# A group's routing work in three steps of VectorE, and its scatters two steps sooner

## The edit

Parts 1 to 7 of a group's routing are done in the route parts of steps v = 0, 1 and 2 in place of steps 0 to 4; the last group's and part 0 stay. PE counts in step v = 1, the step in whose route part VectorE makes the picks; before, it counted in step 3, the step after the picks. GpSimd's schedule of scatters begins two steps sooner.

```diff
--- before.py
+++ after.py
@@ -107,14 +107,14 @@
     if is_group(g, LAST):
         when = {0: (1, 2, 3, 4, 5, 6, 7)}
     else:
-        when = {0: (1,), 1: (2,), 2: (3,), 3: (4, 5), 4: (6, 7)}
+        when = {0: (1, 2), 1: (3, 4), 2: (5, 6, 7)}
     parts = [(g, part) for part in when.get(v, ())] if routed_group(g) else []
     return parts + ([(g + 1, FIRST_PART)] if v == R - 1 and routed_group(g + 1) else [])
 
 
 def counted(g, v):
 
-    return routed_group(g) and not is_group(g, LAST) and v == 3
+    return routed_group(g) and not is_group(g, LAST) and v == 1
 
 
 def early_table(g, v, at):
@@ -133,8 +133,8 @@
 
 def scatters_by(n):
 
-    ready = max(n - 5 - ROUTE_BASE + R, 0) // R
-    wanted = max(min(n, LAST_STEPS - 1) - 4 - ROUTE_BASE, 0) * PER_STEP + max(n - LAST_STEPS + 1, 0) * PER_LAST_STEP
+    ready = max(n - 3 - ROUTE_BASE + R, 0) // R
+    wanted = max(min(n, LAST_STEPS - 1) - 2 - ROUTE_BASE, 0) * PER_STEP + max(n - LAST_STEPS + 1, 0) * PER_LAST_STEP
     return min(ready * SCATTERS, wanted)
```

## The program it belongs to

```python
def reference(x, ...):
    h = _L0_tok_ref(x, ...)                          # (64, 121, 128)
    h = h + _L0_attn_ref(_layernorm(h), ...)
    h = h + _L0_ffn_ref(_layernorm(h), ...)
    return h

def _routing_weights(xf, Wr, br, Wgate, bgate):
    gp = softmax(xf @ Wr + br)                       # 4 groups
    # the two best groups, the second only if the running sum is <= 0.9
    mp = sp_k * act
    rn = mp / (sum(mp) + 1e-9)
    # the same for the 4 experts in each group: ern
    return (w_group[:, :, None] * w_exp * SCALE).reshape(N, E)

for e in range(16):
    out = out + tw[:, e:e+1] * ((silu(xf @ W1[e]) * (xf @ W3[e])) @ W2[e])
```

## The kernel as it stood

| | before |
|---|---|
| time, median of 3 runs | 947.02 us (946.28 to 948.98) |
| profiled execution: its own time / span | 944.89 / 943.1 us |
| PE busy | 746.1 us (79%) |
| VectorE (DVE) busy | 749.0 us (79%) |
| ScalarE (ACT) busy | 590.7 us (63%) |
| GpSimd (POOL) busy | 546.9 us (58%) |
| scatters `routed<-rows_all,slots`, L769 | 256, 1042 ns mean, 207.1 to 588.7 us |
| chain that ended last | PE 43%, DVE 25%, ACT 9%, DMA 7%, issue 7%, POOL 5% |

### One profiled run, no edit

One profiled execution on the slowest core, in us unless ns is written; L12 is line 12 of the kernel. 1 busy time (PEld: TensorE's weight loads), 2 busy tenths in 40 slices (PEclk: granted clock), 3 DMA queues, 4 the chain that ended last, 5 costly groups with the idle time before them and its releaser, 6 DMA issues.

```text
span 943.1 us, 17696 instructions
## 1 busy us (share of the span) xinstructions
PE 746.1 (79%) x4744; PEld 560.0 (59%) x4744; DVE 749.0 (79%) x2169; ACT 590.7 (63%) x1510; POOL 546.9 (58%) x614
## 2 busy tenths in 40 slices
PE   6957888878787878888622899999999999998300
PEld 2325666666566656666521678888788888886200
DVE  0458898999999999999783688888788888887386
ACT  1337998979797989897501456666565666665200
POOL 2057655127777767877777777877444545453500
PEclk9978999999999999999855899999999999999755
DMA  9878754448332323232346998778767676663199
GB/s 219 349 318 320 267 194 181 177 148 279 103 87 60 88 57 85 65 98 62 82 131 236 365 327 275 248 271 357 295 205 261 208 258 220 240 237 144 58 425 392
DMA packets 59860, 197.81 MB, mean 210 GB/s; under 512 B 13331, under 2 KB 30284, under 8 KB 52620
## 3 DMA queue, kind: packets, MB, share of 16 engines
q1 hardware_dynamic: 42556, 166.25, 49.5%
q0 software_dynamic: 17232, 30.70, 10.6%
HBM read 111.64 MB, written 81.24 MB: 205 GB/s over the span
## 4 chain that ended last, share of the span: by engine, by line
PE 43%; DVE 25%; ACT 9%; DMA 7%; issue 7%; POOL 5%; SPq 1%; DVEq 0%; POOLq 0%; ACTq 0%
DVE row_low L1176 5%; DMA resid<-planes 4%; ACT probs L1020 4%; PE scores_ps L920 4%; PE pt_ps L920 4%; PE scores_ps L921 4%; PE scores_ps L919 4%; PE pt_ps L921 3%; POOL routed L769 3%; PE pt_ps L919 3%; PE proj_ps L812 2%; PE dve_ps L812 2%; ACT v_heads L1049 2%; PE o_ps L921 2%; PE act_ps L933 2%
## 5 line engine op out<-in xcount | busy, mean ns | idle before, releaser
L769 POOL DMA_INDIRECT routed<-rows_all,slots x256 | 266.7, 1042 | 81.7 <-issue 81.7
L787 POOL DMA_INDIRECT planes<-resid,out_ids x152 | 159.1, 1046 | 40.6 <-issue 35.8
L1066 ACT ACTIVATE hid_hi<-resid 128x512 fp32r<-128x512 f32 x152 | 96.2, 633 | 111.0 <-DVE resid L1488 111.0
L1020 ACT ACTIVATE probs<-scores_ps,row_low 121x121 f32<-121x121 f32 x512 | 137.9, 408 | 1.9 <-DVE row_low L1176 1.6
L1488 DVE TENSOR_TENSOR resid<-resid,pt_ps 128x512 f32<-128x512 f32 x152 | 104.4, 687 | 38.9 <-PE pt_ps L921 30.4
L1453 DVE TENSOR_TENSOR hid_lo<-resid,hid_hi 128x512 fp32r<-128x512 f32 x152 | 105.5, 694 | 21.2 <-ACT hid_hi L1066 17.5
L1085 ACT ACTIVATE resid<-scores_ps 128x512 f32<-128x512 f32 x152 | 90.8, 598 | 34.7 <-PE scores_ps L921 33.0
L1049 ACT ACTIVATE v_heads<-act_ps,bv_heads,head_mask 128x121 f32<-128x121 f32 x256 | 101.9, 573 | 0.0
L840 PE MATMUL scores_ps<-v_heads,q_cm 64*121 64x484 f32 x256 | 70.6, 622 | 25.4 <-ACT probs L1020 25.4
L1176 DVE TENSOR_REDUCE row_low<-scores_ps 121x8 f32<-121x968 f32 x64 | 74.1, 1158 | 5.1 <-PE scores_ps L840 4.6
L865 PE MATMUL pt_ps<-ident,probs 121*121 121x121 f32 x512 | 75.7, 294 | 0.0
(11 more groups left out here) (220 smaller groups left out, 1927.0 us busy)
## 6 DMA issues: line engine op xcount, KB each, us to landing
w_slot<-halves_w SPq DMA_DIRECT2D x39, 1536.0 KB, 7.1
halves_w<-w_slot SPq DMA_DIRECT2D x14, 1536.0 KB, 6.0
rows_all<-routed SPq DMA_DIRECT2D x39, 328.0 KB, 6.8
planes<-zeros SPq DMA_DIRECT2D x12, 968.0 KB
w_raw<-expert_w SPq DMA_DIRECT2D x11, 768.0 KB, 8.4
conv_in<-planes SPq DMA_DIRECT2D x8, 968.0 KB, 13.4
resid<-planes SPq DMA_DIRECT2D x8, 968.0 KB, 18.4
routed<-pad_rows SPq DMA_DIRECT2D x16, 328.0 KB, 9.3
```

What stands on the lines that cost most here:

```text
L769: pool.indirect_dma_start(out=routed, out_offset=bass.IndirectOffsetOnAxis(ap=slots[:, g, i:i + 1], axis=0), in_=rows[:, g * R + i % R, :] ...
L787: pool.indirect_dma_start(out=planes, out_offset=bass.IndirectOffsetOnAxis(ap=out_ids[:, at, s:s + 1], axis=0), in_=y_rows[:, at, s, :], i ...
L1020: ex = nc.scalar.activation(probs[:, u % 2, h, :], scores_ps[0:SEQ, h // 4, (h % 4) * SEQ:(h % 4 + 1) * SEQ], ACT.Exp, bias=row_low[:, u % ...
L1066: nc.scalar.activation(hid_hi[:, c, :], hid[:, c % 2, :], ACT.Copy).then_inc(hid_hi_done, 1)
```

## Timing with the edit

| | before | after |
|---|---|---|
| time, median of 4 runs each | 946.65 us (944.49 to 948.98) | 967.13 us (966.53 to 967.83) |
| profiled execution: its own time / span | 944.89 / 943.1 us | 966.89 / 965.1 us |
| reduction of sequence 17 / 57 / 63 (the last) starts at | 171.25 / 418.93 / 458.13 us | 169.55 / 435.92 / 477.10 us |
| eight steps, mean of the five groups from sequence 17 to 57 | 49.54 us | 53.27 us |
| last scatter that the first tile waits for | 501.70 us | 517.79 us |

What follows compares the result with a forecast made beforehand. The prediction took VectorE to bound the attention steps and GpSimd's scatters the stretch after them. It set 12.5 us lost in the steps against 10 won by earlier scatters: 2.5 us slower, 949.5 us, range 941 to 959.

Steps and rivals of the forecast that it cites:

- The side: Whole kernel: slower, by 2.5 us; chances 0.46 slower by over 0.3%, 0.33 faster by over 0.3%, 0.21 within 0.3%.
- 1.2 to 1.8 us a group: Attention steps: bunched routing makes two more steps in eight light, each losing 0.6 to 0.9 us.
- 1 us more a group: Attention steps: PE waits for the picks in the same step, so the next step's scores come late; estimated 1 us.
- at the pace of ScalarE and PE, 5.3 us: Light attention steps, without routing work: they run at 5.3 us or a little over, bound by ScalarE and PE.
- The 12.5: Steps ahead of the critical scatters: 5.5 groups x (1.5 + 1) = 14 us lost, less bunching left to buffers, say 12.5.
- the buffers: Attention steps: double buffers absorb part of the bunching, taking the loss from 14 us to say 12.5.
- at most 10.6 us, perhaps 10: End of the steps: eight more GpSimd scatters go ahead of it, 8 x 1.32 us won, perhaps 10 after a backlog.
- should not change: Expert tiles after the steps: their time stays the same; later scatters already ended well ahead of what waits for them.

## Afterwards

### Why the prediction was wrong

The prediction said 949.5 us, within 941 to 959; the kernel took 967.1 us against 946.65. The side was right, the size was not: 2.5 us slower were forecast, 20.5 measured.

- **Main cause of the outcome.** The attention steps got slower by 3.73 us a group of eight (49.54 to 53.27 us), and the last sequence's reduction started 19.0 us later. Three things make that up. PE's clock fell to the lower level in the waits behind the heavy steps, those in which VectorE's routing work is now bunched: with extra matmuls put into these waits, and nothing of VectorE's work changed, eight steps took 51.58 us and the kernel 959.4 us, so 1.7 us a group are the clock. With the bunching alone (PE counts in the step after the picks) and PE kept busy in the same way, eight steps took 50.73 us: 1.2 us a group for light steps, those without routing work, that ScalarE and PE bound at 5.3 us. What is left, 3.7 - 1.7 - 1.2 = 0.8 us, is put down to PE's wait for the picks in the middle of its step. It is a difference and not a run of its own, and the kernel with the bunching alone had its third heavy step one later.
- **"1.2 to 1.8 us a group" for the bunching.** It held as it was meant, at full clock: 1.2.
- **"1 us more a group" for PE's wait.** At full clock it held, as far as the difference of 0.8 tells. Moved alone, without any bunching, the earlier counts cost 1.9 us a group and 13.6 us in all (958.5 against 944.95): there PE waits 3.6 us, and its clock falls behind that as well.
- **The first step that failed: the sum held every duration of PE at its old clock.** It took light steps to run "at the pace of ScalarE and PE, 5.3 us". But the bunched steps leave PE waiting 1.6 to 3.6 us, its clock falls behind most of these waits, and the light step that follows is one of PE at the lower clock: 5.8 to 6.3 us in the changed kernel, up to 7.3 with the bunching alone. The kernel before already showed the fall, once a group (0.75 in the step behind the longest one), harmless there as VectorE filled that step with 6.6 us of work. With this the steps lost 19.0 us where 12.5 were forecast. The 12.5 had also taken something off for the buffers, which no run shows.
- **The second, and the larger by size: "at most 10.6 us, perhaps 10" for the earlier scatters.** With the scatters' schedule alone put back the changed kernel took 972.1 us, a ratio of 1.0282 to the kernel before in place of 1.0215, so they brought about 6 us. Against them stood two terms that the sum lacked. The end of the steps: GpSimd waits for VectorE between the scatters there (4.89 us at one place), so that it is not bound by its own issues alone. With the schedule as it was, the time from the last reduction to the gating scatter (the last that the first tile waits for) rose from 43.6 to 48.8 us (to 46.8 with the earlier counts alone, to 47.8 with the bunching alone); with the earlier scatters it is 40.7. So the stretch got 2.9 us shorter where 10 were forecast. And the landing: the gating scatter took 7.23 us to land in place of 2.60. The store of the last eight sequences is now issued 6.9 us ahead of it (510.88 and 517.79 us; before, 14.8 us ahead, 486.87 and 501.70). The two other kernels with the earlier scatters, the changed one with extra matmuls at some or all of PE's waits, had 5.75 and 6.03 us; those with the old schedule 2.6. That this store is the reason was not tested, and the cause of the long landing stays open.
- **The expert tiles "should not change".** Nearly held: from the first transposes to the end 435.8 us against 434.0.
- **The sum as measured.** 19.0 in the steps, 2.9 less to the gating scatter, 4.1 for its landing and the loads behind it, 1.8 in the tiles: 22.0 us, the difference of the spans. The forecast's own lines, 12.5 lost and 10 won, should have read 19.0 lost in the steps and another 1.2 lost between them and the tiles. Of the 19.5 us by which this sum is above the forecast's 2.5, 6.5 are the steps, 11.2 the scatters with their landing, 1.8 the tiles.

### What to carry to other kernels

When work is bunched on one engine, ask how long that leaves PE waiting and which step follows: if the next one has little work for the others, PE may meet it at its lower clock and set the pace. A dip of the granted clock in the profile before is a warning even where it costs nothing yet. Work moved to the same step as the one that feeds it turns an overlap into a wait in order, so look for what stands behind it in that engine's order. And when issues are moved ahead, ask what the issuing engine waits for between them, and which transfers the last one now lands beside.

### What the runs showed of the hardware

- Waits of PE of about 2 us were followed by the lower clock in most cases, not in all. In the changed kernel, behind 1.81 us (302.57) the step came to 0.70; with the bunching alone, behind 2.87 and 2.94 us, to 0.77 and 0.58. But behind 2.01 us at 284.28 in the changed kernel the transposes of the attention's weights still took 1.11 us, their time at full clock. In the kernel before the one wait of 2.14 to 2.18 us in each of the five groups was followed by 0.75 or 0.76, the one of 1.57 to 1.60 us by 1.00. With matmuls added in all of these waits, which left at most 1.1 us of them, every step of the five groups had a clock of 1.00, in the changed kernel and with the bunching alone.
- Matmuls whose results nobody uses made a kernel faster: 973.2 to 956.1 us with the bunching alone (as a ratio to the kernel before, 1.0285 to 1.0106), 967.1 to 959.4 us for the changed one. Put only behind the first wait, ahead of PE's wait for the picks, they made it slower (977.6 us): the clock had fallen before them in four of five groups, so that they began late (what stood ahead of them ran at 0.50, they themselves at 0.98 in one of these groups) and ended after the picks were ready.
- The costs of two halves of a change need not add: the counts alone cost 1.9 us a group and the bunching alone 3.9, both together 3.7. A likely reason, not tested: a fall of the clock inside a step that VectorE fills costs nothing, as in the kernel before.
- A scatter of rows landed in 2.6 us when the last large store had been issued 14.8 to 17.5 us ahead of it, and in 5.75 to 7.23 us in the three kernels where it had been issued 6.8 to 6.9 us ahead. No run sets the store apart from the rest of the schedule.
